# Dummy products in a transformer kernel's waits for its q and k pieces, and the last block's values issued in four parts

## The chip, the cores and the metric

The kernel runs on the eight cores of one Trainium2 chip, two cores to each of the four sequences of the batch. The cores exchange nothing; each computes keys and values for all 512 tokens of its sequence and queries, attention and MLP for what it needs of them. The metric is the device time of one execution, that of the slowest core, in microseconds (us). TensorE's clock has two levels, 1.2 and 2.4 GHz; the profile shows them as a granted clock of 0.50 and 1.00.

## The reference

Four transformer blocks of width 256, one behind the other, on x of 4 x 512 x 256 in float32:

```python
x = _L0(x)   # rmsnorm, film; one head of 256; MLP 1024, gelu
x = _L1(x)   # layernorm, adaptive scale/shift/gates; 16 heads of 16 over 4 kv heads; MLP
x = _L2(x)   # layernorm, adaptive; 16 heads of 16, gammas; MLP, tanh gelu
x = _L3(x)   # layernorm; below; MLP, tanh gelu

# L3's attention
scores = jnp.einsum('bhqd,bhkd->bhqk', q, k) / np.sqrt(hd)
scores = scores - torus_dist[:, None, :, :] * torus_scale[None, :, None, None]
scores = jnp.where(pad, NEG_INF, scores)
attn = jax.nn.softmax(scores, axis=-1)
out = jnp.einsum('bhqk,bhkd->bhqd', attn, v)
x = x + out @ Wout
```

In blocks 1 and 2 scores, softmax and values are the same without the distance and the mask.

## The kernel before

All engines run hand-written programs and meet at semaphores. Work is in tiles of 128 partitions; a sequence is two halves of 256 tokens (`c` = 0, the core's own, and 1). Products that must be exact to float32 are three products of rounded halves (`..._hi`, `..._lo`, type fp32r); transposes, values and the products on `ones` are plain float32, and each appears in the trace as two records.

**k and q pieces.** Per head 16 rows of q and k are needed in a layout in which one product over 48 rows sums hi x hi, lo x hi and hi x lo. `project_qk` makes k and q in PSUM, ScalarE rounds (`k_rounded`, `q_rounded`), VectorE subtracts (`k_split`, `q_split`), and three DMAs for each half and each of q and k copy them to `k_ring` and `q_ring` (`load_k` L348, `load_q` L353, in the last block `load_q3` on ScalarE's queue). TensorE waits for `k_loaded[c]` and `q_loaded[c]`, 48 increments a block.

**Blocks 1 and 2** (`attention(l)`, L820). An exact maximum of each row of scores is needed first: `peak` (L699) makes scores of two heads in one of three banks `PK`, VectorE reduces them (`peak_max`, L1423), and three peaks later the bank is used again. The first twelve peaks (`EARLY`) need only half 0 and are issued while half 1 is still being normed and projected: 3, 2 and 3 of them ahead of and between `turn_normed` and `project_qk` of half 1 (L995 to L1010), the last four at the head of `attention`. Then TensorE waits for `k_loaded[1]`, for the splits and the values of half 1, and runs `STEPS` steps. A step `s` has peak 12+s, the turned scores of unit `s - LEAD` (LEAD = 8; L743), every second step the values of unit `s - LEAD - LAGV` (L759), and at given steps small work: `turn_shift` (L732) turns the finished maxima of a group of four heads, ScalarE copies them, and a DMA spreads them into `q_ring` (`spread_shift`, L358); the group's turned scores wait for that (`shift_set`). Group 0's shift is turned in step 5, its turned scores begin in step 8. ScalarE takes the exponential of each unit, TensorE is two units ahead of it.

`keep_warm(bank, n)` (L578) issues n products of the ones tile with itself, 128 x 128, into a bank whose content is no longer needed; nobody reads them and they wait for nothing. `WARM[3]` to `WARM[5]` (6, 4, 4) are issued ahead of and between the early peaks.

**The last block** (`attention3`, L893) has units `u` of one head and one tile of 128 queries, 32 in all (`U3`), in groups of eight (`GU`), a group being four heads. In step s TensorE issues `scores3(s)` (which waits for the maximum of unit s-3), then `turn3(s-4)`, four transposes (they wait for that unit's exponential and for the copy of unit s-6 out of PSUM). VectorE adds the scaled distance and takes the maximum (`max3`, L1509), scales the distances of the next head (L1498, half of some on POOL), copies every fourth unit's transposes (L1519); ScalarE takes the exponentials (L1119) and copies the other units (L1129). When a group's eight units are copied, `values3(g)` (L871) issues all its products at once: four key tiles x four heads, 32 records, summed in bank `OB`. Right behind stand `proj_part(g-1)` (L806) and `spread3(g)` (L884). ScalarE takes the output out (`take_out`, L1092); VectorE spreads the reciprocals of the denominators (`spread_rec`) and normalises (`normalise`, three instructions, L1466 to L1470) at step 8g+17 (`LAG3N` = 4). TensorE's order in a step is that of the program, so what stands behind `values3` waits for it.

## Time and profile before

| | |
|---|---|
| median of 3 runs | 475.43 us (473.62 to 476.56) |
| the profiled execution | 475.69 us |
| its slowest core (core 4), first to last instruction | 473.9 us |
| spans of cores 0 to 7 | 471.9, 468.3, 472.0, 473.6, 473.9, 473.3, 468.0, 471.2 us |
| mean granted clock of core 4 | 0.895 (others 0.909 to 0.918) |
| busy on core 4: TensorE, VectorE, ScalarE, GpSimd | 381.5, 272.1, 217.9, 156.4 us |

Block 1 begins on core 4 at about 100 us, block 2 at 237, the last block's attention at 379, and its MLP ends the kernel. TensorE is the busiest engine, but a busy share is a mean over stages with different limits: long stretches of dense products, stretches in which it waits for a transfer, and the last block's attention, in which three engines share each step. So the profile is read by stage: who waits there, what ends the wait, and what clock TensorE is granted.

### The profile page before, as it was taken

Reading aid. Unit: us, or ns where it says so; the run is one execution under the profiler, and the core shown is the slowest. Engines: PE = TensorE matmul, PEld = TensorE weight load, DVE = VectorE, ACT = ScalarE, POOL = GpSimd, SP = SyncE. Lnnn points to the kernel's source line nnn. Section 1 sums busy time; section 2 is a strip of 40 time slices with the busy share of each in tenths; the row PEclk is TensorE's granted clock in tenths of the full one; section 3 lists DMA queues with packets and bytes.
Section 4 is the critical chain, followed back from the end, with each engine's and each line's share of the span. In section 5 each row is a group of like instructions: output and inputs, shape, how many; then the busy total and the mean of one; then the engine's idle time right before and its main releaser. Section 6 shows DMA issues by size and latency. Waiting matters only on the chain. (4 is left out here: it accounts for less than half of the span.)

```text
span 473.9 us, 7388 instructions; the slowest of 8 cores (468.0 to 473.9 us)
## 1 busy us (share of the span) xinstructions
PE 381.5 (81%) x2758; PEld 303.2 (64%) x2758; DVE 272.1 (57%) x611; ACT 217.9 (46%) x464; POOL 156.4 (33%) x240
## 2 busy tenths in 40 slices
PE   7789869956589999998938589999999807877767
PEld 6678558855466666587938466665688705545466
DVE  1842695535467766446526667775266606988342
ACT  3374321510136566744603156558645205967333
POOL 0893593000026501913011048106450105655010
PEclk9799995996759999999968589999999965979999
DMA  7996000891863400000471942200000697000000
GB/s 202 325 313 185 0 1 0 190 143 23 100 125 106 143 3 3 3 12 0 53 83 30 104 137 90 71 3 6 1 9 1 75 117 230 2 1 0 1 0 24
DMA packets 14223, 34.55 MB, mean 73 GB/s; under 512 B 1626, under 2 KB 10459, under 8 KB 12444
## 3 DMA queue, kind: packets, MB, share of 16 engines
q1 hardware_dynamic: 13372, 33.29, 32.6%
q10 hardware_dynamic: 816, 0.79, 1.6%
q8 instruction: 22, 0.36, 0.3%
q14 instruction: 13, 0.11, 0.1%
HBM read 24.90 MB, written 0.95 MB: 55 GB/s over the span
## 5 line engine op out<-in xcount | busy, mean ns | idle before, releaser
L1090 ACT ACTIVATE probsT<-ps 128x512 f32<-128x512 f32 x128 | 70.0, 594 | 38.4 <-PE ps L755 37.5
L428 POOL TENSOR_TENSOR rstd<-veps,neg_half 128x2 f32<-128x2 f32 x15 | 10.5, 700 | 165.8 <-DVE veps L1319 142.0
L1429 DVE TENSOR_REDUCE neg_part<-ps 128x2 f32<-128x512 f32 x64 | 41.2, 685 | 36.3 <-PE ps L708 36.3
L755 PE MATMUL ps<-q_ring,k_ring 128*128 128x256 f32 x256 | 53.5, 301 | 4.3 <-DMA q_ring<-shift 3.6
L708 PE MATMUL ps<-k_ring,q_ring 128*128 128x256 f32 x128 | 32.6, 387 | 29.7 <-issue 17.4
L1436 DVE TENSOR_REDUCE neg_max<-ps 128x1 f32<-128x512 f32 x64 | 42.6, 686 | 19.7 <-PE ps L716 19.7
L755 PEld LDWEIGHTS ps<-q_ring,k_ring 128*128 128x128 f32 x256 | 45.0, 199 | 11.9 <-ACT probsT L1090 4.6
L1151 ACT ACTIVATE hid_hi<-ps,vec 128x256 fp32r<-128x256 f32 x56 | 26.5, 474 | 50.0 <-PE ps L923 50.0
L708 PEld LDWEIGHTS ps<-k_ring,q_ring 128*128 128x128 f32 x128 | 25.7, 268 | 35.7 <-issue 18.4
L458 POOL TENSOR_TENSOR w_lo<-w,w_hi 128x256 fp32r<-128x256 f32 x64 | 47.4, 772 | 0.0
L1030 ACT ACTIVATE h_hi<-hf 128x256 fp32r<-128x256 f32 x30 | 12.5, 418 | 62.1 <-DVE hf L1339 61.6
L768 PE MATMUL ps<-probsT,v_aug 128*32 128x256 f32 x512 | 40.5, 391 | 0.7 <-ACT shift L1083 0.7
L1558 DVE TENSOR_TENSOR hid_lo<-ps,hid_hi 128x256 fp32r<-128x256 f32 x56 | 23.4, 422 | 30.1 <-ACT ps L1152 30.1
L923 PE MATMUL ps<-h_hi,w_hi 128*128 128x256 f32 x112 | 34.9, 311 | 7.0 <-DVE hid_lo L1558 6.2
L934 PE MATMUL ps<-w_hi,hid_hi 128*128 128x256 f32 x112 | 33.0, 295 | 2.6 <-DVE hid_lo L1558 2.6
L1119 ACT ACTIVATE probs<-probs,neg_max 128x512 f32<-128x512 f32 x32 | 23.1, 722 | 25.0 <-DVE neg_max L1509 25.0
L1509 DVE CUSTOM_DVE_ANT_0 probs<-dist_h,ps 128x512 f32<-128x512 f32 x32 | 21.3, 675 | 20.8 <-PE ps L853 20.8
L934 PE MATMUL ps<-w_lo,hid_hi 128*128 128x256 f32 x112 | 32.3, 289 | 0.0
L934 PE MATMUL ps<-w_hi,hid_lo 128*128 128x256 f32 x112 | 32.3, 288 | 0.0
L923 PE MATMUL ps<-h_lo,w_hi 128*128 128x256 f32 x112 | 32.1, 287 | 0.0
L923 PE MATMUL ps<-h_hi,w_lo 128*128 128x256 f32 x112 | 32.1, 287 | 0.0
L853 PE MATMUL ps<-k_ring,q_ring 128*128 128x512 f32 x32 | 17.3, 554 | 15.8 <-DMA k_ring<-stage 14.6
(160 smaller groups left out, 977.1 us busy)
## 6 DMA issues: line engine op xcount, KB each, us to landing
w<-in_w SPq DMA_DIRECT2D x8, 1024.0 KB, 10.2
k_ring<-stage SPq DMA_DIRECT2D x18, 256.0 KB, 7.0
ada_rest<-in_ada_w SPq DMA_DIRECT2D x1, 3584.0 KB, 30.2
w_qkv<-in_wqkv SPq DMA_DIRECT2D x4, 768.0 KB, 7.6
q_ring<-stage SPq DMA_DIRECT2D x12, 256.0 KB, 11.4
k_ring<-sel_rows SPq DMA_DIRECT2D x1, 2560.0 KB
w_o<-in_wo SPq DMA_DIRECT2D x3, 512.0 KB, 3.6
rows<-in_rows SPq DMA_DIRECT2D x1, 1152.0 KB, 16.3
```

Of the source, the lines that this page charges most:

```text
L458: last = TT(lp, wp, hp, ALU.subtract)
L708: last = mm(ps[:, bank, NC * j:NC * (j + 1)], q_ring[:, 0, i, P * qt:P * (qt + 1)], k_ring[:, i, toks(half)], start=True, stop=True)
L755: last = mm(ps[:, TS[u % 2], NC * j:NC * (j + 1)], k_ring[:, i, P * kt:P * (kt + 1)], q_ring[:, c, i, :], start=True, stop=True)
L768: last = mm(ps[Q4 * j:Q4 * (j + 1), OB, 0:NC], v_aug[:, kt, gg % G * GH + j, :], probsT[:, (u + j // 2) % PT, NC * (j % 2):NC * (j % 2 + 1 ...
L923: last = mm(ps[:, PK[f % 2], 0:NC], w[:, t, P * f:P * (f + 1)], a[:, c, t, :], start=(k == 0), stop=(k == len(terms) - 1))
L934: last = mm(ps[:, MLP_BANK[c], D * i:D * (i + 1)], a[:, f % RING, tok], w[:, f, :], start=(f == 0 and k == 0 and i == 0), stop=(f == FT - ...
L1090: A(probsT[:, u % PT, :], ps[:, TS[u % 2], :], ACT.Exp).then_inc(S["exp_done"], 1)
L1119: A(probs3[:, u % P3, :], probs3[:, u % P3, :], ACT.Exp, bias=neg_max3[:, u:u + 1], scale=-1.0, accum_out=den3[:, u % CT, u // CT:u // CT ...
L1151: A(hid_hi[:, f % RING, :], ps[:, PK[f % 2], 0:NC], GELU[l], bias=b)
L1429: V.tensor_reduce(neg_part[:, half, g, qt, 2 * pair:2 * (pair + 1)], ps[:, bank, :].rearrange("p (j n) -> p j n", j=2), AX.X, ALU.max, neg ...
L1436: V.tensor_reduce(neg_max[:, gg, qt, j:j + 1], ps[:, bank, :], AX.X, ALU.max, negate=True).then_inc(S["max_done"], 1)
L1558: TT(hid_lo[:, f % RING, :], ps[:, PK[f % 2], 0:NC], hid_hi[:, f % RING, :], ALU.subtract).then_inc(S["hid_split"], 1)
```

## The change

Four edits of TensorE's program, two that go with them:

- `WARM[3]`, the products ahead of the first early peaks, goes from 6 to 38 in block 1 and 30 in block 2.
- In `attention(l)` the wait for `k_loaded[1]` moves behind the waits for the splits and the values, and 15 products stand between (`WARM_SECOND`). In each of the first eight steps one product stands ahead of the peak.
- In `attention3` the waits for `k_split` and `v_stored` move ahead of the waits for the loads, and 54 products stand between (`WARM_LAST`).
- `values3(g)` becomes `values3(g, k)`, one key tile (eight records) at a time, in the four steps 8g+14 to 8g+17 in place of all in step 8g+14; `proj_part(g-1)` and `spread3(g)` go behind the last part. ScalarE's `take_out` comes three steps later, VectorE's `normalise` too (`LAG3N` = 7).

```diff
-WARM = (16, 8, 3, 6, 4, 4, 8, 5)
+WARM = (16, 8, 3, {1: 38, 2: 30}, 4, 4, 8, 5)
+WARM_SECOND = 15
+WARM_LAST = 54
+LAG3V = NT - 1
...
-LAG3N = 4
+LAG3N = 7
...
             def attention(l):
                 early_peaks(l, EARLY - sum(EARLY_BEFORE))
-                pe.wait_ge(k_loaded[1], 48 * l)
 
                 pe.wait_ge(S["k_split"], seq(l, 1))
                 pe.wait_ge(S["q_split"], seq(l, 1))
                 pe.wait_ge(S["v_stored"], seq(l, 1))
+                keep_warm(TS[0], WARM_SECOND)
+                pe.wait_ge(k_loaded[1], 48 * l)
                 for s in range(STEPS):
+                    if s < LEAD:
+                        keep_warm(TS[0], 1)
                     if EARLY + s < U:
                         peak(l, EARLY + s)
...
-            def values3(g):
-                for u in range(GU * g + GU - 2, GU * g + GU):
-                    copy3(u)
-                pe.wait_ge(S["ev3_act"], copied(GU * g + GU - 1, False))
-                pe.wait_ge(S["ev3_dve"], copied(GU * g + GU - 1, True))
-                if g:
-                    pe.wait_ge(S["out_taken"], group(LAST, g - 1))
-                for k in range(NT):
-                    for j in range(GH):
-                        last = mm(ps[Q4 * j:Q4 * (j + 1), OB, 0:NC], v_aug[:, k, GH * g + j, :], probsT3[g % 2][:, j, k, :],
-                                  start=(k == 0), stop=(k == NT - 1))
-                last.then_inc(S["values_done"], 1)
+            def values3(g, k):
+                if k == 0:
...
+                for j in range(GH):
+                    last = mm(ps[Q4 * j:Q4 * (j + 1), OB, 0:NC], v_aug[:, k, GH * g + j, :], probsT3[g % 2][:, j, k, :],
+                              start=(k == 0), stop=(k == NT - 1))
+                if k == NT - 1:
+                    last.then_inc(S["values_done"], 1)
...
             def attention3():
+                pe.wait_ge(S["k_split"], seq(LAST, 1))
+                pe.wait_ge(S["v_stored"], seq(LAST, 1))
+                keep_warm(TS[0], WARM_LAST)
                 pe.wait_ge(k_loaded[0], 48 * LAST)
...
-                pe.wait_ge(S["k_split"], seq(LAST, 1))
-                pe.wait_ge(S["v_stored"], seq(LAST, 1))
-                for s in range(U3 + LAG3T + LAG3E + 2):
+                for s in range(U3 + LAG3T + LAG3E + 2 + LAG3V):
...
                     u -= LAG3E + 1
-                    if u >= 0 and u % GU == GU - 1:
-                        values3(u // GU)
-                        if u >= GU:
-                            proj_part(LAST, u // GU - 1)
-                        spread3(u // GU)
+                    k = (u + 1) % GU
+                    if GU - 1 <= u < U3 + NT - 1 and k < NT:
+                        g = (u + 1) // GU - 1
+                        values3(g, k)
+                        if k == NT - 1:
+                            if g:
+                                proj_part(LAST, g - 1)
+                            spread3(g)
...
-                    keep_warm(TS[0], WARM[3])
+                    keep_warm(TS[0], WARM[3][l])
...
             def attention3():
-                for s in range(U3 + LAG3T + LAG3E + 2):
+                for s in range(U3 + LAG3T + LAG3E + 2 + LAG3V):
...
-                    u -= LAG3E + 1
+                    u -= LAG3E + 1 + LAG3V
                     if u >= 0 and u % GU == GU - 1:
                         take_out(LAST, u // GU)
```

## Rows read from the trace of the kernel before

**Rows 1.** The page's first line.

```profile
span 473.9 us, 7388 instructions; the slowest of 8 cores (468.0 to 473.9 us)
```

**Rows 2.** Waits of TensorE, whole span: us in total, times, longest.

```profile
PE ps L708 <- issue: 17.4, 2, 9.4
PE ps L853 <- DMA k_ring<-stage: 14.6, 1, 14.6
```

**Rows 3.** Windows of core 4: length, engines' busy us (instructions), PEclk, DMA share, GB/s.

```profile
101.40:105.10 3.70, 0.00 (x0) 0.00 (x0) 0.65 (x4) 0.00 (x0) 0.69 (x1) 1.00 1.12 133
105.10:110.70 5.60, 0.00 (x0) 0.00 (x0) 0.00 (x0) 0.00 (x0) 0.00 (x0) 0.50 0.72 86
129.10:142.60 13.50, 11.58 (x45) 9.20 (x46) 8.49 (x16) 4.42 (x7) 2.79 (x4) 0.50 0.67 120
144.60:190.00 45.40, 44.79 (x376) 29.53 (x375) 31.02 (x62) 28.60 (x56) 16.52 (x28) 1.00 0.17 54
262.10:266.60 4.50, 0.78 (x2) 0.48 (x2) 1.72 (x3) 0.00 (x0) 0.00 (x0) 0.50 1.13 120
402.00:409.00 7.00, 5.88 (x37) 4.08 (x35) 7.00 (x18) 7.00 (x20) 5.10 (x9) 1.00 0.01 2
411.20:419.10 7.90, 5.37 (x33) 3.67 (x31) 7.83 (x20) 5.70 (x15) 5.26 (x8) 1.00 0.00 0
419.10:426.00 6.90, 6.21 (x42) 3.54 (x43) 5.22 (x11) 4.77 (x12) 3.35 (x5) 0.51 0.01 2
```

**Rows 4.** Order of time, block 1: start, length, engine, line, records, [idle before].

```profile
99.89 1.50 PE L581 MATMUL ps<-ones 128*128 128x128 f32 x12
110.76 1.62 PE L708 MATMUL ps<-k_ring,q_ring 128*128 128x256 f32 x6 [9.37 <-issue]
111.56 1.88 DVE L1429 TENSOR_REDUCE neg_part<-ps 128x2 f32<-128x512 f32 x3 [9.44 <-PE ps L708]
112.17 1.91 PE L581 MATMUL ps<-ones 128*128 128x128 f32 x8
114.55 1.29 DVE L1429 TENSOR_REDUCE neg_part<-ps 128x2 f32<-128x512 f32 x2 [0.46 <-PE ps L708]
129.10 3.57 PE L708 MATMUL ps<-k_ring,q_ring 128*128 128x256 f32 x12 [4.87 <-DMA k_ring<-stage]
137.18 0.77 PE L755 MATMUL ps<-q_ring,k_ring 128*128 128x256 f32 x2 [1.91 <-DMA q_ring<-shift]
143.08 0.64 PE L768 MATMUL ps<-probsT,v_aug 128*32 128x256 f32 x8
```

**Rows 5.** Order of time, block 2, TensorE and VectorE.

```profile
262.08 0.80 PE L708 MATMUL ps<-k_ring,q_ring 128*128 128x256 f32 x2 [2.95 <-DVE neg_part L1429]
266.61 3.57 PE L708 MATMUL ps<-k_ring,q_ring 128*128 128x256 f32 x12 [3.73 <-DMA k_ring<-stage]
274.60 0.40 PE L708 MATMUL ps<-k_ring,q_ring 128*128 128x256 f32 x2
275.04 0.69 DVE L1429 TENSOR_REDUCE neg_part<-ps 128x2 f32<-128x512 f32 x1 [0.98 <-PE ps L708]
```

**Rows 6.** Order of time, last block's attention, TensorE and VectorE.

```profile
393.75 2.35 PE L853 MATMUL ps<-k_ring,q_ring 128*128 128x512 f32 x4 [14.57 <-DMA k_ring<-stage]
409.10 1.93 PE L880 MATMUL ps<-probsT,v_aug 128*32 128x256 f32 x32
422.09 3.64 PE L880 MATMUL ps<-probsT,v_aug 128*32 128x256 f32 x32
427.40 0.69 DVE L1509 CUSTOM_DVE_ANT_0 probs<-dist_h,ps 128x512 f32<-128x512 f32 x1 [3.04 <-PE ps L853]
441.36 0.69 DVE L1509 CUSTOM_DVE_ANT_0 probs<-dist_h,ps 128x512 f32<-128x512 f32 x1 [3.59 <-PE ps L853]
```

**Rows 7.** Waits of VectorE on core 0, from 394 to 452 us.

```profile
DVE probs L1509 <- PE ps L853: 17.9, 3, 14.2
```

**Rows 8.** DMA issues of block 1 from 118 to 124.3, median us to landing.

```profile
dist<-in_dist SPq DMA_DIRECT2D x1, 512.0 KB, 12.7
```

More of the change, by code:

```diff
@@ L869, in copy3 @@
                     pe.wait_ge(S["ev3_act"], copied(u, False))
-            def values3(g):
-                for u in range(GU * g + GU - 2, GU * g + GU):
-                    copy3(u)
-                pe.wait_ge(S["ev3_act"], copied(GU * g + GU - 1, False))
-                pe.wait_ge(S["ev3_dve"], copied(GU * g + GU - 1, True))
-                if g:
-                    pe.wait_ge(S["out_taken"], group(LAST, g - 1))
-                for k in range(NT):
-                    for j in range(GH):
-                        last = mm(ps[Q4 * j:Q4 * (j + 1), OB, 0:NC], v_aug[:, k, GH * g + j, :], probsT3[g % 2][:, j, k, :],
-                                  start=(k == 0), stop=(k == NT - 1))
-                last.then_inc(S["values_done"], 1)
+            def values3(g, k):
+                if k == 0:
+                    for u in range(GU * g + GU - 2, GU * g + GU):
+                        copy3(u)
+                    pe.wait_ge(S["ev3_act"], copied(GU * g + GU - 1, False))
+                    pe.wait_ge(S["ev3_dve"], copied(GU * g + GU - 1, True))
+                    if g:
+                        pe.wait_ge(S["out_taken"], group(LAST, g - 1))
+                for j in range(GH):
[3 more added lines that the diff above has]
+                    last.then_inc(S["values_done"], 1)
             def spread3(g):
@@ L907, in attention3 @@
                     u -= LAG3E + 1
-                    if u >= 0 and u % GU == GU - 1:
-                        values3(u // GU)
-                        if u >= GU:
-                            proj_part(LAST, u // GU - 1)
-                        spread3(u // GU)
+                    k = (u + 1) % GU
[3 more added lines that the diff above has]
+                        if k == NT - 1:
+                            if g:
+                                proj_part(LAST, g - 1)
+                            spread3(g)
                 proj_part(LAST, G - 1)
```

## The prediction

> **What bounds the kernel now.** I read the page first: the profiled execution spans 473.9 us on its slowest core, 475.69 us as timed, so 1.8 us lie around the span; the median of the three runs is 475.43, which I treat as the same number less 0.3 [rows 1]. Then the waits of TensorE: its idle time sits in few places. 17.4 us are two waits ahead of the first maximum products of blocks 1 and 2, and 14.6 us is one wait ahead of the last block's first scores; all three end when q and k pieces have landed in the rings [rows 2]. The change fills waits, so it can't shorten these by itself: the loads end them. What it can change is the clock after them. The windows view shows that. In block 1 the granted clock is 1.00 while TensorE has just stopped and 0.50 (1.2 instead of 2.4 GHz) before the load has landed; it is 0.50 again for 13.5 us of block 1 behind the second load, and also in block 2; dense work afterwards runs at 1.00 with TensorE busy 44.8 of 45.4 us, so time lost ahead of it isn't made up later [rows 3]. In the last block VectorE is busy 7.00 of 7.00 us and sets the pace while TensorE has slack (5.88); but from 419.1 to 426 the clock is 0.50, TensorE is busy 6.21 of 6.9 and VectorE only 5.22 [rows 3]. The rows by time show why: 32 records of values in one burst took 1.93 us at full clock and 3.64 at half, and VectorE stood idle 3.04 and 3.59 us behind two such bursts [rows 6].
>
> **Prices.** Twelve records of products on the ones tile took 1.50 us, eight at the low clock 1.91 [rows 4]. A product is two records. Without the drain of the last one (a pair of 0.40 us spaced 0.12 leaves 0.28 [rows 5]; about 0.42 at the low clock) that is 0.11 and 0.21 us a record, so 0.22 us a product at full clock and 0.43 at half.
>
> **First waits of blocks 1 and 2.** 6 products become 38 and 30: 76 records x 0.11 = 8.4 us and 60 x 0.11 = 6.6. In block 1 they run from 99.89 to 108.3; the load lands at 110.76 [rows 4], which leaves 2.4 us idle instead of 9.4. In block 2 the wait of 8.0 us (17.4 less 9.4 [rows 2]) leaves 2.7. They cost nothing: 10.9 us of cover in block 1 against 8.4. What they may give is the stage from 110.76 at full clock. There the first maximum waited 0.80 us for its peak (110.76 to 111.56 [rows 4]); at full clock the same step took 0.44 (274.60 to 275.04 [rows 5]): 0.36. The fourth waited 0.46 for a peak behind eight product records at 0.21 [rows 4]; at 0.11 those are 0.8 us earlier, so it waits for nothing: 0.46. Sum 0.8 us a block; the chunk's k and q leave that much earlier, so the second load lands earlier too. In block 1 the clock fell 3.7 us after TensorE had stopped [rows 3], in block 2 behind an idle stretch of 2.95 [rows 3, 5]; against 2.4 and 2.7 us of idle time that are left I hold it likely to stay up in block 1 and two in three in block 2. Bounds 0 and 1.6, taken 1.3.
>
> **Second waits.** 15 products = 3.3 us, behind the peaks, in a wait of 4.87 us in block 1 [rows 4]: hidden. In block 2 they start at about 262.6 and the load lands at 266.61, so 0.7 us is spare at full clock [rows 5]. But TensorE had been idle 2.95 us just before [rows 5] and the clock is 0.50 from 262.1 [rows 3]; each product at half costs 0.21 more, so three are free, and if it stays low for all fifteen the stage starts 2.5 us late. What waits behind them is the whole TensorE queue, so peaks, the shift and its DMA. The wait for the load now stands after the splits' waits; those were over anyway. Then eight products, one ahead of each of the first eight peaks: 0.22 us beside a maximum every 0.63 us (three in 1.88 [rows 4]); a product and a peak pair (0.24) need 0.46, hidden at full clock; at half 0.43 + 0.43 = 0.86, so 0.23 late in each step, 1.8 us for eight. At full clock the first maximum comes 0.36 earlier less the product's 0.22, and the shift's product is shorter; but the shift's transfer then queues behind what is left of the loads (in block 1 the table of distances among them, issued right behind the q pieces and 12.7 us on its way [rows 8], so landing shortly before the first turned scores at 137.18 [rows 4]). I take 0.1 us in block 1, 0.3 in block 2.
>
> Behind it, from 137.18 to 143.08, six steps and a turn took 5.9 us [rows 4]. At full clock VectorE's 0.63 a step plus the turn (0.6) makes 4.4: 1.5 us. TensorE still idles ahead of it, waiting for the shift, and the clock may fall there: half of it, 0.8. Block 2 had part of it at full clock already (the pair at 274.60 took 0.40 [rows 5]): 0.4. Bounds for both together: -3.6 (all steps and products at half) and +3.0.
>
> **Last block.** 54 products, 108 x 0.11 = 11.9 us, behind k_split and v_stored; TensorE stopped at 379.2 (393.75 less 14.57 [rows 6]), so they end by 392 with 1.7 us spare. The first score comes 0.3 us earlier; VectorE sets the pace up to the first values either way.
>
> The values: nothing is removed, the 32 records of a group become 8 in each of four steps, 0.48 us each at full clock. From 402 to 409 lie six steps of scores and turn: about 0.8 us of TensorE each (5.88 us busy, less what overlaps [rows 3]) and 7.00 / 5.5 = 1.3 of VectorE, whose sixth runs over the end. So a part fits in a step's slack; in the fourth step the projection part (about 1.0) and the spread (0.2) come on top, 2.5 us, which the two steps that TensorE is ahead cover (2.6). The idle times of VectorE, 3.04 + 3.59 = 6.6 us [rows 6], fall to about 0.3 each: 6.0 on this core. Core 0 has only 17.9 - 14.2 = 3.7 us of them [rows 7], so 3.1 there; its span is 471.9. ScalarE copies the group's output three steps later, VectorE normalises it three steps later; the consumers are the next group's spread and projection part, eight steps on. In the tail nothing moves: parts without scores between them run back to back, and the normalisation (1.1 us) lies beside the 1.93 us of the last values.
>
> **A rule against it.** From 402 to 409, ahead of the first values at 409.10 [rows 6], TensorE did nothing but scores and transposes (turn3), and the clock was 1.00 throughout [rows 3]. The Trainium skill, TensorE: Matmul & The Clock Gate, Part 4 (PE-mode transpose), says that the full clock "doesn't engage" for transposes, which don't count as a busy TensorE the same way. By that rule the four steps of each eight that hold no values would let the clock fall however the values are spread; by the row they need not. This hangs on how idle the stretch is: the clock fell at 419.1 after a stretch with TensorE busy 5.37 of 7.9 us, the part of the loop with the normalisation in VectorE [rows 3]. With the change that normalisation lies beside the next group's values instead, so I go by the row.
>
> **Sum.** 1.3 + 0.4 + 1.2 + 0.3 + 6.0 = 9.2 us on the profiled core, which would be at 464.7. Core 0 gets 1.3 + 0.4 + 1.2 + 0.3 + 3.1 = 6.3: 465.6. The slowest of eight is what counts, and each core has its own moments at which the clock falls: I add 0.5. Span 466.1, with 1.8 around it 467.9, less 0.3 for the median: **467.6 us**, 1.6% faster.
>
> **Rivals.**
> 1. The clock falls in the last block all the same, as the skill's rule would have it. Then a group takes what it took at half clock (427.40 to 441.36 is 14.0 us between VectorE's two restarts [rows 6]) and splitting saves only what VectorE could do meanwhile, I estimate 1 to 2 us. With the 3.2 of blocks 1 and 2: 475.4 - 4.7 = 470.7. For: scores and turns are thin work. Against: the 7 us at 1.00.
> 2. The products don't bridge the waits: 2.4 to 2.7 us of idle time suffice for a fall, and the two stages run as before. Only 0.3 + 4.5 us from the last block: 470.6. For: in block 2 the clock was down after 2.95 us [rows 3, 5]. Against: in block 1 it held 3.7.
> 3. Slower: the products themselves run at the low clock. Place: the 54 of the last block. At 0.43 they take 23.2 us, from 380 to 403 against a load at 393.75: 9.5 us late. It decides from eight slow products on (spare 1.7 / 0.21). With block 2's 2.5 and the steps' 3.6, against 5 still gained in the last block: 475.4 + 9.5 + 6.1 - 5 = 486.0; with the 54 alone and the other gains kept, 477 to 480. Against: at 379.2 the clock was 1.00 and TensorE would be idle under a microsecond.
> 4. No change: the waits end with the loads, VectorE sets the pace in the last block anyway, and another core is then the slowest. 473 to 476. Against: core 0, two microseconds ahead of the slowest, has these idle times too [rows 7], and whatever is saved in blocks 1 and 2 is saved on every core.
>
> **Chances.** Forecast 0.60 (its own range 464 to 470.5), rival 1 0.12, rival 2 0.11, rival 3 0.08, rival 4 0.09. Range 463 to 473.5: the low end takes the upper bounds (1.6, 3.0 and the full 6.6 on the slowest core), the high end rivals 1 and 2 and part of 4. One per cent, 4.75 us, is about what a measurement can tell from no change. Faster by more (below 470.7): the forecast and half of rivals 1 and 2, 0.71; within it: the other half and rival 4, 0.21; slower: rival 3, 0.08.
>
> **What would show it.** Clock 1.00 from the first products of blocks 1 and 2 through the first peaks, with k_ring products at 0.8 us less; no idle time of VectorE over 1 us behind values in the last block, and its stage from first scores to last values 5 to 7 us shorter; products ended before 393. Wrong, if product records of 0.42 us stand ahead of the loads' landing, if the first scores start later after their k pieces than now, or if the clock is 0.50 between two groups' values with VectorE idle.

## The result, and the profile after

The changed kernel takes 470.5 us, the median of four runs (469.44 to 471.72), against 476.0 us for the kernel before in the same comparison (four runs, 473.62 to 477.09). The ratio is 0.989, with a 95% interval of 0.984 to 0.994: about 1.1% faster. The forecast was 467.6 us, 1.6% faster, with its own range to 470.5. In some executions the cores of one die run at a lower clock than the others and longer; medians and ratios here leave these out (one of ten of products_only, one of four of gap_fed, and one in each of the two later series of the kernel before).

The head of the profile page after (the second line is the row of granted clocks, in tenths, in 40 slices of the span) answers to [rows 1]:

```profile
span 467.9 us, 8010 instructions; the slowest of 8 cores (462.3 to 467.9 us)
PEclk9899998998989999999998989999999999999999
```

The slowest span fell from 473.9 to 467.9 us. The mean of the eight spans fell from 471.5 to 464.65, 6.9 us, so 0.9 us of the mean gain did not reach the slowest core. That is core 7 now.

The same two clocks stand by core in the list of cores:

```profile
core 4: 465.9 us, clock 0.971
core 7: 467.9 us, clock 0.974
```

Core 4 had a mean granted clock of 0.895 before. A clock of 0.5 for a time t lowers the mean by t/2 over the span, so it had been low for (1 - 0.895) x 2 x 473.9, about 99 us, and is low now for (1 - 0.971) x 2 x 465.9 = 27 us. So 72 us at half clock went away on this core, and the core became 8.0 us shorter. Laid over TensorE's own records, the 99 us divide into 36 in which TensorE was idle and 63 in which it was busy; now they are 1 and 26. So waits, where nothing runs that could be slow, are about half of what went away. In the other 37 us TensorE was busy; had it set the pace in all of them, the half clock would have cost 18 us there, and 8.0 were gained, so much of it ran where something else set the pace. That is the first thing to learn here: the clock row shows where to look, it isn't a sum of what there is to gain.

Windows of core 4 after, in the columns of [rows 3]:

```profile
129.10:142.60 13.50, 10.46 (x71) 8.20 (x70) 9.07 (x17) 5.40 (x9) 2.80 (x4) 0.87 0.69 139
136.00:143.00 7.00, 6.64 (x41) 5.12 (x42) 3.71 (x7) 3.87 (x8) 2.80 (x4) 0.76 0.32 104
245.40:252.00 6.60, 5.89 (x36) 5.71 (x36) 5.31 (x11) 0.83 (x2) 1.27 (x1) 0.74 0.01 2
393.00:402.00 9.00, 8.31 (x36) 6.45 (x36) 8.95 (x24) 8.28 (x22) 7.39 (x11) 0.67 0.32 137
402.00:409.00 7.00, 6.09 (x49) 3.89 (x53) 6.97 (x16) 6.39 (x16) 5.77 (x10) 1.00 0.01 4
419.10:426.00 6.90, 5.42 (x42) 3.66 (x42) 5.88 (x16) 5.23 (x14) 4.33 (x9) 1.00 0.00 0
```

Three things are to be seen. The stage behind block 1's second load (first line, 0.50 before) runs at 0.87. What is left of the low clock in that stage lies behind the wait for the shift, where 136 to 143 has 0.76. The first stage of block 2 still has a fall in it (0.74). And in the last block the clock is low for the first steps (0.67 from 393), then 1.00 to the end of the kernel on this core, also from 419.1 where it had been 0.51.

To see where the time went I measured, on every core, the time between the first records of two lines, and took the mean over the eight cores. The stages are those of the prediction's sum:

| stage (us, mean of 8 cores) | before | after | gained | forecast |
|---|---|---|---|---|
| block 1, first maximum product to first q/k projection product | 6.98 | 6.27 | 0.71 | 0.65 |
| block 2, the same | 6.98 | 6.49 | 0.49 | 0.65 |
| block 1, from there to the first turned scores | 19.63 | 19.73 | -0.10 | 0.1 |
| block 2, the same | 20.48 | 20.30 | 0.18 | 0.3 |
| block 1, first turned scores to first values | 5.67 | 5.06 | 0.61 | 0.8 |
| block 2, the same | 5.09 | 4.10 | 0.99 | 0.4 |
| both blocks, first values to the MLP | 116.02 | 115.44 | 0.58 | 0 |
| last block, last q/k projection product to first score | 16.36 | 16.35 | 0.01 | 0.3 |
| last block, first score to last group's first value | 50.42 | 47.12 | 3.30 | 6.0 on core 4, 3.1 on core 0 |

Blocks 1 and 2 gave 3.46 us, and 2.9 were forecast. The last block gave 3.30. Its last line is where a step of the forecast was wrong, and it splits in two: the stretch from the first to the last score got 6.81 us shorter (45.44 to 38.63), and the stretch from the last score to the last group's values got 3.51 us longer (4.98 to 8.49).

TensorE's order of time in the last block, core 4 after (start, length, line, records, [idle before]); the loop first, then the tail:

```profile
390.73 0.93 PE L859 MATMUL ps<-k_ring,q_ring 128*128 128x512 f32 x3 [1.29 <-issue]
...
422.76 0.64 PE L886 MATMUL ps<-probsT,v_aug 128*32 128x256 f32 x8
...
429.25 0.50 PE L859 MATMUL ps<-k_ring,q_ring 128*128 128x512 f32 x1
...
432.26 0.63 PE L867 MATMUL ps<-ident,probs 128*128 128x128 f32 x4 [1.50 <-ACT probsT L1140]
...
434.55 1.13 PE L818 MATMUL ps<-w_o,va 128*128 128x256 f32 x4
...
435.73 1.04 PE L867 MATMUL ps<-ident,probs 128*128 128x128 f32 x8
437.75 1.93 PE L886 MATMUL ps<-probsT,v_aug 128*32 128x256 f32 x32 [0.98 <-DVE probsT L1530]
```

The bursts of 32 records are gone from the loop: each part is 0.64 us of eight records, between scores. In the tail, behind the last score at 429.25, three parts of the third group, a projection part and a spread (for which the 1.13 us at 434.55 and its neighbours stand here) now stand between the turns of the last scores, and the last group's 32 records (437.75) wait for the last of those turns. Before, the third group's whole burst, its projection part and its spread stood ahead of the last score:

```profile
436.25 3.56 PE L880 MATMUL ps<-probsT,v_aug 128*32 128x256 f32 x32
439.74 1.13 PE L815 MATMUL ps<-w_o,va 128*128 128x256 f32 x4
...
440.85 0.48 PE L853 MATMUL ps<-k_ring,q_ring 128*128 128x512 f32 x1
...
445.82 0.42 PE L880 MATMUL ps<-probsT,v_aug 128*32 128x256 f32 x4 [0.98 <-DVE probsT L1519]
```

VectorE in the tail of core 4 after. The waits for scores, 6.6 us before behind the first one, are down to 1.1; but a new one has come:

```profile
428.49 0.40 DVE L1477 TENSOR_TENSOR va<-va,ps 128x256 f32<-128x256 f32 x1
...
430.11 0.67 DVE L1520 CUSTOM_DVE_ANT_0 probs<-dist_h,ps 128x512 f32<-128x512 f32 x1
...
436.81 0.69 DVE L1530 COPY probsT<-ps 128x512 f32<-128x512 f32 x1 [3.76 <-PE ps L867]
```

So the second of the two idle times (3.59 us) was moved, not removed: VectorE waits 3.76 us for the turn whose copy it makes. The normalisation (428.49 to 430.1) stands ahead of the last three maxima, the exponentials and copies of ScalarE come after these, and TensorE waits 1.50 us at 432.26 for one of them.

### The profile page after: what moved, and what is told of

It reads as the page before. It is cut to its first block and busy times, and to the rows that moved or that the text cites. A ratio compares the mean times of both kernels' runs of the same rounds, so it can differ in the third digit from the quotient of the medians.

```text
span 467.9 us, 8010 instructions; the slowest of 8 cores (462.3 to 467.9 us)
## 1 busy us (share of the span) xinstructions
PE 401.2 (86%) x3070; PEld 324.8 (69%) x3070; DVE 271.9 (58%) x611; ACT 217.9 (47%) x464; POOL 156.3 (33%) x240
## 5 line engine op out<-in xcount | busy, mean ns | idle before, releaser
L584 PE MATMUL ps<-ones 128*128 128x128 f32 x454 | 60.6, 289 | 5.0 <-DMA k_ring<-stage 2.8
L584 PEld LDWEIGHTS ps<-ones 128*128 128x128 f32 x454 | 57.5, 204 | 6.9 <-DMA k_ring<-stage 3.2
L758 PEld LDWEIGHTS ps<-q_ring,k_ring 128*128 128x128 f32 x256 | 44.0, 194 | 13.0 <-ACT probsT L1101 4.7
L711 PE MATMUL ps<-k_ring,q_ring 128*128 128x256 f32 x128 | 28.6, 332 | 9.2 <-issue 5.5
L711 PEld LDWEIGHTS ps<-k_ring,q_ring 128*128 128x128 f32 x128 | 21.1, 218 | 13.4 <-issue 6.7
```

What stands on the lines that cost most here:

```text
L584: mm(ps[:, bank, 0:P], ones[:], ones[:], start=True, stop=True)
L711: last = mm(ps[:, bank, NC * j:NC * (j + 1)], q_ring[:, 0, i, P * qt:P * (qt + 1)], k_ring[:, i, toks(half)], start=True, stop=True)
L758: last = mm(ps[:, TS[u % 2], NC * j:NC * (j + 1)], k_ring[:, i, P * kt:P * (kt + 1)], q_ring[:, c, i, :], start=True, stop=True)
```

## The experiments

The diffs below are against the changed kernel, where nothing else is said.

My theory after this result had three parts. In the last block it is the split that gives the time, partly by removing the bursts and partly by holding the clock, and the tail gives some of it back. In blocks 1 and 2 the products hold the clock where they run, and where an idle time is left ahead of them they may come too late. The rivals were that the products in the last block's wait, or a fed clock alone, did what the split is credited with; and that the products ahead of each step only cost.

### values_only: the last block's change without any product

```diff
-WARM = (16, 8, 3, {1: 38, 2: 30}, 4, 4, 8, 5)
+WARM = (16, 8, 3, {1: 6, 2: 6}, 4, 4, 8, 5)
...
-                keep_warm(TS[0], WARM_SECOND)
...
-                    if s < LEAD:
-                        keep_warm(TS[0], 1)
...
-                keep_warm(TS[0], WARM_LAST)
```

> The kernel before with the last block's values in four parts (and the later normalisation and take-out) alone; no products added. Theory: blocks 1 and 2 take what they took before. In the last block the stretch from the first score to the last score shrinks from 44 to 47 us to 38.5 to 39.5, and the stretch from the last score to the first record of the last group's values grows from 4.98 to about 8.5, because group 2's parts, its projection part and its spread now stand ahead of the last turns. Net 2 to 5 us by core, 473 us or 0.9935 of before. Rival (the full clock that the 54 products bring is what shortens the loop): the loop stays at 42 us or more and the ratio at 0.998 to 1.0.

Ten runs have a median of 475.48 us against 476.71 for the kernel before, ratio 0.998 (0.995 to 1.000). Windows of core 4, and then, in order of time, the wait ahead of its first score:

```profile
380.00:390.00 10.00, 0.34 (x1) 0.38 (x2) 0.00 (x0) 0.00 (x0) 0.00 (x0) 0.50 1.11 150
393.00:402.00 9.00, 8.34 (x41) 6.45 (x39) 9.00 (x24) 8.51 (x24) 7.68 (x12) 0.72 0.18 76
402.00:409.00 7.00, 6.41 (x50) 3.49 (x49) 6.97 (x17) 5.67 (x15) 5.61 (x9) 1.00 0.00 1
```

```profile
389.65 2.35 PE L856 MATMUL ps<-k_ring,q_ring 128*128 128x512 f32 x4 [14.77 <-DMA k_ring<-stage]
```

The stage from first score to last group's values is 47.36 us (mean of the cores), against 50.42 before and 47.12 in the changed kernel. So in this profile the split alone brings 3.06 of the 3.30 us of the stage, and the 54 products add 0.24 to it; the first score comes 0.2 us later than before. Without the products the clock is 0.50 in the wait, yet 1.00 from 402 on. The 473 us that were expected did not come: the total gained only 1.2 us, less than the stage. The profiled run had one core at 474.8 us and the other seven between 462.9 and 471.5, so the latest core may hide part of it. How the total divides isn't settled by that.

### products_only: the products, with the values as before

The lags, loop bounds and the body of values3 are those of the kernel before, too.

```diff
-                        values3(g, k)
-                        if k == NT - 1:
-                            if g:
-                                proj_part(LAST, g - 1)
-                            spread3(g)
+                        values3(u // GU)
+                        if u >= GU:
+                            proj_part(LAST, u // GU - 1)
+                        spread3(u // GU)
```

> The kernel before with the products in the waits and in the first eight steps alone; values in one burst. Theory: block 1 from first peak to the projection of the second half 6.1 us on most cores (7.0 before), block 2 6.1 to 6.8; turned scores to first values 5.0 and 3.75 us (6 and 5 before); last block's loop as before, 44 to 47 us. Together 3 to 3.5 us, 472.5 us or 0.993. Rival (products only pay in the last block): ratio 0.998 to 1.0 and the block 1 and 2 stretches within 0.3 us of before.

Nine runs, 474.05 us, ratio 0.995 (0.992 to 0.998). Blocks 1 and 2, from block 1's first maximum product to the last block's last q/k projection product, take 264.66 us, as in the changed kernel (264.59) and 3.4 less than before (268.05). The last block's stage takes 49.08, 1.34 less than before. In the stages of one profile each, the halves give 3.2 us (values) and 4.7 (products), 7.9 together, and the changed kernel 6.8; the excess of 1.1 lies in the last block's stage (3.06 and 1.34 for 3.30). The mean of all cores over all runs, in the table at the end of this section, has it the other way: 2.3 and 2.8, 5.1 together, and 6.6 for the changed kernel. So how the halves add up isn't settled.

One core of this profile shows what the bursts cost when the clock doesn't fall. Core 2, where the granted clock is 1.00 through the whole loop, its clock from 402 to 426 and VectorE's waits for scores:

```profile
402.00:426.00 24.00, 19.00 (x158) 13.00 (x159) 23.60 (x54) 19.84 (x49) 14.77 (x23) 1.00 0.00 1
```

```profile
DVE probs L1515 <- PE ps L858: 16.0, 3, 13.9
```

VectorE stands idle 16.0 - 13.9 = 2.1 us for scores behind the bursts, where core 4 of the kernel before had 6.6. And the stage from first score to last group's values takes 47.54 us with its bursts kept, against 47.02 on the same core of the changed kernel, which has 1.00 throughout too. On the other seven cores here the clock falls at least once in the loop, and the stage takes 48.4 to 50.4 us; in the changed kernel it takes 47.0 to 47.2 on every core. So at full clock the split is worth about 0.5 us of this stage, as the tail takes back what the loop gains, and the rest of its 3.3 us comes with falls of the clock behind the first values, which every core had before and none has now. That is one core of one profile, and no run was made to hold it.

### burst_fed: the bursts kept, one product ahead of every turn

Against products_only:

```diff
                     copy3(u - 2)
+                keep_warm(TS[u % 2], 1)
                 for k in range(NT):
```

> products_only with one more product in each step of the last block's loop, ahead of the unit's transposes, so that TensorE is busier there and the clock stays at 1.00; values still in one burst of 32 records. It tells the clock from the burst. If the half clock under the bursts made VectorE's idle times (3.04 and 3.59 us on core 4), they fall to about 1 us each and the loop is 41 to 42 us: 0.985 to 0.988 of before. If the length of the burst itself makes them, the clock is 1.00 throughout, the idle times stay above 2 us and the ratio is that of products_only.

Four runs, 472.05 us, ratio 0.991 (0.987 to 0.994). Core 5, TensorE's second burst and the windows around it:

```profile
418.47 1.93 PE L886 MATMUL ps<-probsT,v_aug 128*32 128x256 f32 x32
```

```profile
414.00:422.00 8.00, 6.48 (x62) 4.63 (x62) 7.33 (x18) 5.68 (x14) 5.34 (x8) 1.00 0.00 0
422.00:430.00 8.00, 6.40 (x46) 5.25 (x45) 7.93 (x20) 5.80 (x14) 4.75 (x8) 1.00 0.01 2
```

The waits of VectorE on that core for scores, in the kernel with bursts and products alone and in this one:

```profile
DVE probs L1515 <- PE ps L858: 17.8, 4, 14.1
```

```profile
DVE probs L1516 <- PE ps L858: 17.1, 3, 14.1
```

At a clock of 1.00 a burst is 1.93 us long as forecast, and VectorE still stands idle 17.1 - 14.1 = 3.0 us for scores besides the first wait. On core 4 it is 17.3 - 13.9 = 3.4 in this kernel, and was 20.8 - 14.2 = 6.6 before. The loop isn't shortened by feeding it: 44.08 us from first to last score, as with products alone (44.09), against 38.63 with the split. But this doesn't refute the rival that a fed clock does what the split does, because the 32 added products have a price of their own: on the three cores whose clock was 1.00 through the loop the stage to the last group's values takes 49.04 to 49.08 us, and core 2 of products_only took 47.54 with the same bursts and without the products. Of the 3.0 us of idle time some 0.9 are theirs by the same comparison, and 2.1 the bursts' own length. By this comparison the 6.6 us that I had read behind core 4's bursts were one third the bursts' own length and two thirds the low clock.

### tail_turns_first: in the tail, turns ahead of the third group's last parts

```diff
+                        if g != G - 2 or k < 2:
+                            values3(g, k)
...
+                    if s == U3 + LAG3T:
+                        for k in range(2, NT):
+                            values3(G - 2, k)
+                        proj_part(LAST, G - 3)
+                        spread3(G - 2)
```

> The changed kernel with the last two parts of group 2's values, projection part 1 and spread 2 moved from steps 32 and 33 to behind the last turn (step 36), and ScalarE's take-out of group 2 with them. Theory (what was won in the loop is given back because these stand ahead of the last four turns): the stretch from the last score to the last group's values falls from 8.5 us to 6.2 to 6.8, the whole 1.5 to 2.3 us below the changed kernel, about 0.985 of before. Rival (the stretch is set by VectorE's normalisation and the exponentials behind it): it stays at 8 us or more and the ratio at 0.989.

Four runs, 470.64 us, ratio 0.987 (0.983 to 0.991). From the last score to the last group's values it takes 8.22 us instead of 8.49; 6.2 to 6.8 were expected. This theory of the tail fell, and the rival that was put beside it (8 us or more, set by VectorE's normalisation and the exponentials behind it) fits. TensorE on core 4:

```profile
430.42 0.63 PE L867 MATMUL ps<-ident,probs 128*128 128x128 f32 x4 [1.50 <-ACT probsT L1146]
...
433.35 1.07 PE L886 MATMUL ps<-probsT,v_aug 128*32 128x256 f32 x16
...
435.63 1.93 PE L886 MATMUL ps<-probsT,v_aug 128*32 128x256 f32 x32
```

The turns end earlier, but the work taken from between them (433.35 to 435.6) now stands ahead of the last values, and the 1.50 us wait for ScalarE's copy is still there and empty. Here a change of order that moved work out of one place of the chain into another gained 0.3 us.

### tail_filled: the same work moved into the wait, the normalisation behind the last maximum

```diff
+                        if g == G - 2:
+                            if k == 1:
+                                for k in range(1, NT):
+                                    values3(g, k)
...
+                    if s == U3 + LAG3T:
+                        proj_part(LAST, G - 3)
+                        spread3(G - 2)
...
+                    if s == U3 + 1:
+                        out_taken3(G - 3)
```

> The changed kernel with its tail reordered: group 2's last three values parts together in step 31, so they lie in the 1.50 us in which TensorE waits for a copy; projection part 1 and spread 2 behind the last turn, where it waits for the last copies; VectorE's normalisation of group 1 after its last maximum instead of ahead of the last three. Theory (the tail is a chain of VectorE's normalisation, maxima, exponentials and copies, with TensorE's parts between, and work put into its waits leaves it): from last score to last group's values 5.5 to 6.5 us, against 8.49 in the changed kernel and 8.22 with the parts only moved back; first score to last values 45 us or less against 47.1; 2 us or 0.004 less than the changed kernel. Rival (ScalarE's exponentials and copies are the bound there): it stays at 7.7 us or more.

Five runs, 468.32 us, ratio 0.983 (0.978 to 0.988). TensorE on core 4:

```profile
428.88 1.50 PE L886 MATMUL ps<-probsT,v_aug 128*32 128x256 f32 x24
...
431.75 1.12 PE L867 MATMUL ps<-ident,probs 128*128 128x128 f32 x8 [0.34 <-ACT probsT L1150]
432.70 1.03 PE L818 MATMUL ps<-w_o,va 128*128 128x256 f32 x4
...
433.88 1.93 PE L886 MATMUL ps<-probsT,v_aug 128*32 128x256 f32 x32
```

The three parts stand where the wait of 1.50 us was, and the projection part fills the one for the last copy. With the normalisation behind it, VectorE's last maximum starts 1.28 us behind the last score instead of 2.50. The stage from last score to last values is 5.86 us, from first score to last values 44.31 (47.12 in the changed kernel), 2.8 us less, and the median is 2.2 below the changed kernel's. So the tail held 2.6 us that another order takes out (8.49 to 5.86). Two things were changed at once, the place of TensorE's parts and that of VectorE's normalisation; tail_turns_first, which moved parts alone and to another place, gained 0.3, and the normalisation alone wasn't tried.

### gap_fed: products ahead of the last early maximum product as well

```diff
             def attention(l):
-                early_peaks(l, EARLY - sum(EARLY_BEFORE))
+                early_peaks(l, EARLY - sum(EARLY_BEFORE) - 1)
+                keep_warm(W[1], {1: 2, 2: 11}[l])
+                early_peaks(l, 1)
```

> The changed kernel with 11 more products in block 2 (2 in block 1) ahead of the twelfth peak, in the 2.95 us (0.73) in which TensorE waits for a maximum there. Theory (the clock falls in that wait in block 2, and the 15 products behind it then run at the half clock past the load's landing): block 2 from the projection to the thirteenth peak is 13.0 to 13.3 us on all cores, where it was 13.0 to 13.7 in the changed kernel and up to 15.0 in products_only; no half clock between 257 and 262 us. Rival (the spread of that stretch comes from the load itself): still 13.7 or more on some cores though the clock is 1.00.

Three runs, 469.26 us, ratio 0.984 (0.978 to 0.990). Core 5 in block 2: first the changed kernel, in order of time and in the window from 258 to 262, then this one.

```profile
258.45 0.50 PE L711 MATMUL ps<-k_ring,q_ring 128*128 128x256 f32 x2 [2.95 <-DVE neg_part L1440]
258.80 5.36 PE L584 MATMUL ps<-ones 128*128 128x128 f32 x32
263.91 0.48 PE L711 MATMUL ps<-k_ring,q_ring 128*128 128x256 f32 x2
```

```profile
258.00:262.00 4.00, 3.54 (x19) 3.55 (x20) 2.19 (x4) 0.00 (x0) 0.00 (x0) 0.64 1.13 114
```

```profile
256.39 0.50 PE L711 MATMUL ps<-k_ring,q_ring 128*128 128x256 f32 x2 [0.48 <-DVE neg_part L1442]
256.73 3.51 PE L584 MATMUL ps<-ones 128*128 128x128 f32 x30
261.17 0.49 PE L584 MATMUL ps<-ones 128*128 128x128 f32 x2 [0.93 <-DMA k_ring<-stage]
```

```profile
258.00:262.00 4.00, 3.07 (x28) 2.88 (x27) 0.20 (x2) 0.00 (x0) 0.00 (x0) 1.00 1.14 116
```

In the changed kernel the idle time of 2.95 us is followed by a fall, the sixteen products (fifteen and the first step's) take 5.36 us instead of some 3.7 (32 records at the 0.117 us of the rows below), and the maxima start late. With the gap fed the fifteen take 3.51, and TensorE then waits 0.93 us for the load: the load sets the start again. From the first projection product to the 13th maximum product of block 2 it takes 12.98 to 13.26 us on all eight cores, where the changed kernel has 12.99 to 13.70. That is 0.3 us in the mean, and it isn't seen in the whole: from block 1's first maximum product to the end the profile has 356.28 us (356.11 in the changed kernel), and the mean span of all runs is 465.3 (464.9).

### no_step_products: the changed kernel without the product ahead of each of the first eight steps

```diff
                 for s in range(STEPS):
-                    if s < LEAD:
-                        keep_warm(TS[0], 1)
                     if EARLY + s < U:
```

> The changed kernel without the one product ahead of each of the first eight peaks of blocks 1 and 2. Theory (they hold the clock until the turned scores begin, at 0.22 us for the first of them): projection to thirteenth peak 0.22 us shorter in both blocks, turned scores to first values longer, back to 5.5 to 6 us in block 1 and 5 in block 2 on most cores; net 1 to 1.5 us slower than the changed kernel. Rival (peaks at full clock need no help): turned scores to first values stay at 5.0 and 4.1 us and the kernel is 0.4 us faster.

Ten runs, 472.19 us, ratio 0.990 (0.987 to 0.993). Core 4 in block 1, in order of time and by windows:

```profile
136.89 0.77 PE L758 MATMUL ps<-q_ring,k_ring 128*128 128x256 f32 x2 [2.25 <-DMA q_ring<-shift]
```

```profile
129.10:142.60 13.50, 10.92 (x56) 7.88 (x54) 8.92 (x17) 5.09 (x9) 2.80 (x4) 0.62 0.70 132
136.00:143.00 7.00, 6.11 (x35) 4.62 (x36) 3.42 (x6) 3.79 (x7) 2.80 (x4) 0.67 0.32 99
```

Without them the way to the 13th maximum product is 0.24 us shorter in block 1 (11.56 against 11.80), so one step product stands on the path. But the clock is 0.62 where it was 0.87, and from turned scores to values it takes 5.69 and 5.19 us in blocks 1 and 2, against 5.06 and 4.10, 1.7 us together. From block 1's first maximum product to the end the whole is 359.15 us against 356.11; of these 3 us, 1.2 lie behind the first values, where two cores take 60.6 and 60.7 us in one block (most take 57.3 to 58.9), as a single core of the kernel before does (60.49 us). The mean span of all runs is 2.3 us longer without the step products (467.3 against 464.9). The medians differ less (ratios 0.990 and 0.989, each with an interval of 0.6 to 1%), so how much of it reaches the slowest core isn't shown.

### combined: the filled tail, the fed gap, longer first waits, the step product behind the maximum's

Against tail_filled, with gap_fed's three lines as well:

```diff
-WARM = (16, 8, 3, {1: 38, 2: 30}, 4, 4, 8, 5)
+WARM = (16, 8, 3, {1: 40, 2: 41}, 4, 4, 8, 5)
...
-                    if s < LEAD:
-                        keep_warm(TS[0], 1)
                     if EARLY + s < U:
                         peak(l, EARLY + s)
+                    if s < LEAD:
+                        keep_warm(TS[0], 1)
```

> tail_filled and gap_fed together, the step products behind their peak instead of ahead, and 40 and 41 products in the first waits instead of 38 and 30 (0.7 us of idle time left in block 2 instead of 2.7). Theory: block 2 from first peak to projection 6.1 us on all cores (6.1 to 6.8 before), projection to thirteenth peak 11.55 and 12.9 on average, last block as tail_filled; 3.5 us less than the changed kernel, 0.980 to 0.983 of the kernel before. Rival: products that run at the half clock where the load lands early (9.1 us after the first product on one core) eat it: 0.987.

Six runs, 467.32 us, ratio 0.980 (0.975 to 0.984), 2.0% ahead of the kernel before. It has the lowest median here, but its interval overlaps that of tail_filled, and in the profiles tail_filled is the shorter one from block 1's first maximum product to the end (352.72 against 353.75 us). The first stage of block 2 takes 6.10 or 6.11 us on all eight cores (6.11 to 6.81 in the changed kernel), so with 41 products in its wait no core is slowed by a fall there; the way to the 13th maximum product is 12.88 us in block 2, as before the change; the last block's stage takes 44.57. Two things went against it. Block 1 takes 5.41 us from turned scores to values, more than the tail_filled kernel's 4.54, though kernels with the same block 1 differ there too (4.41 to 5.24 in products_only, burst_fed, tail_turns_first, tail_filled and the changed kernel). And the first score comes 16.91 us behind the last q/k projection product, on every core about 0.55 later than before. Core 4:

```profile
378.74 12.30 PE L584 MATMUL ps<-ones 128*128 128x128 f32 x108 [0.94 <-DVE v_aug L1405]
392.96 2.05 PE L861 MATMUL ps<-k_ring,q_ring 128*128 128x512 f32 x4 [1.93 <-issue]
```

The 54 products (108 records) take 12.30 us, 0.11 a record, so they aren't slow; the wait behind them is longer (1.93 us against 1.29). Why this load lands later wasn't tried, nor was the place of the step product by itself.

The list of cores of every run gives a steadier figure than the slowest core does, the mean span of all eight cores over all runs:

| kernel | runs | mean span, us (standard error) |
|---|---|---|
| before, first and second series | 18, 15 | 471.6 (0.2), 471.6 (0.2) |
| changed | 4 | 464.9 (0.1) |
| values_only | 10 | 469.3 (0.2) |
| products_only | 9 | 468.8 (0.3) |
| burst_fed | 4 | 468.0 (0.4) |
| tail_turns_first | 4 | 466.0 (0.2) |
| tail_filled | 5 | 463.8 (0.7) |
| gap_fed | 3 | 465.3 (0.3) |
| no_step_products | 10 | 467.3 (0.2) |
| combined | 6 | 462.7 (0.3) |

## Why the prediction was right or wrong

**The direction was right, the gain too large.** A gain of 7.8 us was forecast (475.43 - 467.6), 5.5 was measured. As a ratio the forecast is 0.9835; the measured interval begins at 0.9843. The measured 470.5 us is the upper end of the forecast's own range.

**Prices.** 0.22 us for a product at full clock and 0.43 at half were right. The 108 records of the last block's wait took 12.30 us, 0.23 a product; eight records at the low clock on core 7 took 1.91, as in [rows 4].

**First waits of blocks 1 and 2.** Forecast 1.3 us, measured 0.71 + 0.49 = 1.20. The idle times that were left are as worked out: 2.08 us on core 4 and 2.52 on core 7 for 2.4. What remained a guess was whether the clock survives them. It did on six cores of eight in block 1, and the two on which it fell are those with the longest idle times (2.52 and 2.79 us; the six had 0.44 to 2.08). The two kinds, core 4 after, and then core 7 after with the window behind its load:

```profile
110.64 0.95 PE L711 MATMUL ps<-k_ring,q_ring 128*128 128x256 f32 x6 [2.08 <-issue]
```

```profile
108.96 1.61 PE L711 MATMUL ps<-k_ring,q_ring 128*128 128x256 f32 x6 [2.52 <-issue]
110.37 1.91 PE L584 MATMUL ps<-ones 128*128 128x128 f32 x8
```

```profile
109.00:112.40 3.40, 3.40 (x16) 3.40 (x17) 2.53 (x5) 0.00 (x0) 0.00 (x0) 0.50 0.00 0
```

Core 4 runs its stage in 6.11 us, core 7 in 6.85. In block 2 the two-in-three was too hopeful: from 242 to 249 six of the eight cores have 0.76 and two 1.00. But on core 5 the stage began at 244.01 with a clock of 1.00 to 245.4 and took 6.21 us all the same; on core 4, low from 245.4, it took 6.81. So part of the gain was there. Core 7 lost it in both blocks and became the slowest core: its stages from block 1's first maximum product to the end gained 4.3 us, where the mean gained 6.8. The 0.5 us allowed for the slowest core was the right kind of term; the mean span gained 0.9 us more than the slowest.

**Second waits.** Forecast 0.4 us for both blocks, measured 0.08 (-0.10 and 0.18). Two errors of size. "a product and a peak pair (0.24) need 0.46, hidden at full clock" holds for seven of the eight; the one ahead of the first maximum is paid, as the prediction's own next sentences had it, and costs 0.24 us in block 1 (no_step_products). In block 2, where combined has the product behind the maximum's, the way is 0.24 shorter than in gap_fed (12.88 against 13.12 in the mean). And block 2's fifteen, which the text saw might run at half ("if it stays low for all fifteen the stage starts 2.5 us late"), did so in part on four cores (0.57 to 0.64 from 258 to 262) and made these 0.3 to 0.7 late. gap_fed, with 1.00 there on all eight cores, has none of it.

**Behind it.** Forecast 0.8 + 0.4, measured 0.61 + 0.99. The sum was 0.4 too small, and the shares were wrong: before, only one core of eight had block 2's 3.76 us there, the others 5.0 to 5.7, and I had taken one pair of records on core 4 as a sign that part of it ran at full clock already. Now six have 3.76. no_step_products (5.69 and 5.19, with a clock of 0.67 from 136 to 143 where it was 0.76) showed that the step products carry a part of it.

**Last block's first score.** Forecast 0.3 us earlier, measured 0.01. The load sets it. The 54 products ran at full clock and ended ahead of it, so the main part of rival 3 didn't happen; in this stage they bought next to nothing either, since the first steps of the last block are thin and the clock fell in them anyway (0.67 from 393 to 402, and 0.72 in values_only without any product).

**The values.** This is the step that was wrong. Its words were "The idle times of VectorE, 3.04 + 3.59 = 6.6 us [rows 6], fall to about 0.3 each" and "In the tail nothing moves". On core 4 the stage got 5.05 us shorter (445.82 - 393.75 = 52.07 to 437.75 - 390.73 = 47.02) for 6.0, on core 0 2.20 for 3.1, and 3.30 in the mean. These 0.9 us are the difference of two larger errors. From first to last score the gain was 8.56 us on core 4 and 5.71 on core 0, 2.6 more than forecast on either. From the last score on, 3.5 us were lost where nothing was to move. Both have one source: splitting the third group's values puts three of its parts, with a projection part and a spread, behind the last score, where they had stood ahead of it. That shortens the loop and lengthens the tail. I had followed what each part costs in the loop and not which of them cross its end, and that the total came out within 0.9 us is in part luck. The mechanism was only partly right too: the 6.6 us were not divided between the bursts and the clock, and core 2 of products_only, at full clock, has 2.1 us of them and a stage only 0.5 us longer than with the split. tail_filled took 2.6 us out of the tail, so the tail's loss was one of order; tail_turns_first showed that it wasn't the order of the turns alone.

**Rivals.** Rival 1, that the clock falls in the loop anyway, did not happen in this profile: the changed kernel has 1.00 from 402 to 426 on all eight cores (core 4 had 0.86 before), and values_only 0.91 on one core and 0.97 to 1.00 on the other seven. It isn't gone for good: in gap_fed two cores have 0.93 there, in combined 0.93 and 0.95, and their stage is 1.0 to 1.7 us longer than that of the others. The Trainium skill, TensorE: Matmul & The Clock Gate, Part 4 (PE-mode transpose), has the full clock not engaging for transposes. The fall that the prediction derived from it didn't come, since scores and transposes with parts of values between them held 1.00 for the 24 us; what transposes alone would do can't be read here, as scores stand between them everywhere. Rival 2 holds for one part: block 1's first wait on two cores, block 2's on six. Rival 3 holds for block 2's fifteen products alone, at 0.3 to 0.7 us on four cores. Rival 4 fell: every core's span got shorter, though another core is the slowest now.

## What to carry to other kernels

A burst that is split moves work past the end of its loop: before adding up what the loop gains, write down the order of the last steps and see what now stands ahead of the last result. Count a low clock only where work on the path runs in it: with 72 us of it gone, 8 us were gained here, and part of those by the split. Before a change of order is credited with a gain, look for a core that has kept its clock without it: one such core here points to the clock for most of what the split gave. Products that fill a wait are free as long as the load ends later than they do, and an idle time just ahead of them can take that margin away; fill that one too, or fill it instead.

## What the hardware showed that I had not expected

- The clock was held by an even spread of thin work as well as by added products. In the last block the split without any product has 1.00 from 402 to 426 on core 4 and at least 0.97 on all but one core; before, these 24 us had 0.86 on core 4 and 0.93 on five others. The products with the bursts kept (products_only) have 1.00 on six cores, 0.98 and 0.93 on the other two.
- Idle times of nearly the same length end differently. 2.08 us on core 4 kept 1.00, 2.52 us on core 7 was followed by 0.50; ahead of block 2, 2.71 us was followed by a fall on cores 0 and 4 and not on core 2; and 2.95 us in block 2 was followed by a fall on core 5 but not on core 4, whose fifteen products took 3.51 us at 260.91. What decides it wasn't settled; where under a microsecond was left, as in gap_fed (0.48 and 0.93 us on core 5), all eight cores had 1.00 from 258 to 262.
- At a clock of 1.00 the bursts of 1.93 us left VectorE idle for 2.1 us in all (core 2 of products_only), and for 3.0 with one more product in each step (core 5 of burst_fed).
